# Weight-block sums of the seven-product matrix multiplication: added on GpSimd in every tile, or added once, kept in DRAM and loaded

### Which function is being tuned?

```python
def rmsnorm(x, w):
    return x * jax.lax.rsqrt(jnp.mean(x * x, axis=-1, keepdims=True) + EPS) * w
def global_latent_attn(x, wq, w_kv_down, w_k_up, w_v_up, wo):   # causal, 16 heads of 64, 4 KV heads
    q = split_heads(x @ wq, H)
    latent = x @ w_kv_down
    k = split_heads(latent @ w_k_up, KVH)
    v = split_heads(latent @ w_v_up, KVH)
    q, k = (rope(q, BASE_G), rope(k, BASE_G))
    q, k = (qk_norm(q), qk_norm(k))
    k, v = (repeat_kv(k), repeat_kv(v))
    return merge_heads(sdpa(q, k, v, causal)) @ wo
def local_gqa_attn(x, wq, wk, wv, wo):                          # the same without latent, window of 256
    ...
def _L0_attn_ref(hidden, ...):
    x = hidden
    x = x + global_latent_attn(rmsnorm(x, norm1_w), g_wq, g_kv_down, g_k_up, g_v_up, g_wo)
    x = x + local_gqa_attn(rmsnorm(x, norm2_w), l_wq, l_wk, l_wv, l_wo)
    return x
x = L0_attn_hidden                        # (8, 2048, 1024) float32
xn = _layernorm(x, axis=-1)
s = _L0_attn_ref(xn, ...)
g = _silu(_L0_ffn_ref(xn, ...))           # gate, up, down with quantised weights and activations, inner size 4096
x = x + s * g
```

### What does the change do?

Each sum is made by POOL in the first tile only (groups g below 9); after the addition it is stored to a DRAM tensor `sums` of 9 x 4 x 128 x 512 floats. In the other three tiles POOL issues a DMA load of the stored sum into the same quarter of `acc` instead of adding. The single semaphore of the sums becomes one per quarter for additions (`sw0..3`), loads (`sv0..3`) and stores (`sd0..3`). The host lays the weight slices out block by block, with the block that only the sums need last, and the later tiles load the first 1536 of 2048 columns of those slices. The first units of the first local layer wait until the last stores have read `acc`.

```diff
@@ -30,6 +30,9 @@
 PAIR_HEADS = [(0, 4), (8, 12), (1, 5), (9, 13), (2, 6), (10, 14), (3, 7), (11, 15)]
 
 
+BLOCK_ORDER = ((0, 0), (1, 0), (1, 1), (0, 1))
+
+
 def _even_odd(heads):
 
     ev = np.concatenate([64 * heads[i] + np.arange(0, 64, 2) for i in (0, 2, 1, 3)])
@@ -49,14 +52,21 @@
     return w[:, cols].reshape(n, 128, -1).transpose(1, 0, 2).reshape(128, -1)
 
 
+def _block_rows(w, cols):
+
+    a = w[:, cols].reshape(2, 4, 128, 2, 128)
+    return np.concatenate([a[h, :, :, b].transpose(1, 0, 2).reshape(128, 512) for h, b in BLOCK_ORDER], axis=1)
+
+
 def weight_slices(wq, wk, wv, wo, up):
 
     allc = np.arange(256)
-    q = [_slice_rows(wq, _even_odd([i, 4 + i, 8 + i, 12 + i])) for i in range(4)]
+    rows_of_in, rows_of_out = (_slice_rows, _block_rows) if up is not None else (_block_rows, _slice_rows)
+    q = [rows_of_in(wq, _even_odd([i, 4 + i, 8 + i, 12 + i])) for i in range(4)]
     rows = np.concatenate([64 * h + np.arange(64) for pair in PAIR_HEADS for h in pair])
-    o = [_slice_rows(wo[rows], np.arange(256 * j, 256 * j + 256)) for j in range(4)]
+    o = [rows_of_out(wo[rows], np.arange(256 * j, 256 * j + 256)) for j in range(4)]
     if up is None:
-        return np.stack([_slice_rows(wk, _even_odd(range(4)))] + q + [_slice_rows(wv, allc)] + o)
+        return np.stack([_block_rows(wk, _even_odd(range(4)))] + q + [_slice_rows(wv, allc)] + o)
     else:
         u = np.concatenate([wk[:, _even_odd(range(4))], wv], axis=1)
         u = _slice_rows(u, np.arange(512))
@@ -603,7 +613,14 @@
 
 PRODUCT = counts_of("pp")
 READ = {key: c + 1 for c, key in enumerate(key for key in PRODUCT if key[1] in (P6, P2, P7, P3))}
-WEIGHT_SUM = counts_of("sw")
+
+
+def wait_weight_sum(e, k, g, c):
+
+    if g < 9:
+        e.wait_ge(k.sem["sw%d" % c], g + 1)
+    else:
+        e.wait_ge(k.sem["sv%d" % c], 16 * (g - 8))
 
 
 def product(g, c):
@@ -719,9 +736,10 @@
     return k.acc[:, c * 512:c * 512 + 512]
 
 
-def w_blocks(k, w):
-
-    return wslice(k, w).rearrange("p (h k b n) -> p h k b n", h=2, k=4, b=2)
+def w_block(k, w, h, b):
+
+    c = BLOCK_ORDER.index((h, b)) * 512
+    return wslice(k, w)[:, c:c + 512].rearrange("p (k n) -> p k n", k=4)
 
 
 def halves(ap, a=0, n=TW):
@@ -812,7 +830,9 @@
 def load_slice(e, k, w):
     if w >= 3:
         wait_slice_end(e, k, w - 3)
-    e.dma_start(out=wslice(k, w), in_=k.wsl[w % 20]).then_inc(k.sem["wl%d" % (w % 3)], 16)
+    n, j = w // 10, w % 10
+    used = 1536 if n > 1 and (j < 5 if n % 2 else j > 5) else 2048
+    e.dma_start(out=wslice(k, w)[:, 0:used], in_=k.wsl[w % 20, :, 0:used]).then_inc(k.sem["wl%d" % (w % 3)], 16)
 
 
 def sync_attention(e, k, ev):
@@ -1001,7 +1021,8 @@
     m, p = k.sem, PRODUCTS[c]
     out, t, layer = step_of(g)[1], n // 2, n % 2
     w = slice_of_group(g)
-    A, X, first = w_blocks(k, w), token_blocks(source(k, n, out)), g % 9 in (0, 4)
+    A11, A12, A22 = w_block(k, w, 0, 0), w_block(k, w, 1, 0), w_block(k, w, 1, 1)
+    X, first = token_blocks(source(k, n, out)), g % 9 in (0, 4)
     phase = 8 * n
     if c == 0:
         e.wait_ge(m["wl%d" % (w % 3)], 16 * (w // 3 + 1))
@@ -1012,16 +1033,16 @@
             e.wait_ge(m["cx"], g - 2)
         if first:
             e.wait_ge(m["ao"] if out else m["w"], 8 * n + 4 if out else 4 * n + 2)
-        lhs, rhs = [A[:, 0, a, 0, :] for a in range(4)], [X[:, a, 0, :] for a in range(4)]
+        lhs, rhs = [A11[:, a, :] for a in range(4)], [X[:, a, 0, :] for a in range(4)]
     elif p == "P5":
         if g > 1:
             e.wait_ge(m["cc"], READ[(g - 2, P7)])
-        e.wait_ge(m["sw"], WEIGHT_SUM[(g, 0)])
+        wait_weight_sum(e, k, g, 0)
         if first:
             e.wait_ge(m["tx"], phase + 2)
         lhs, rhs = sum_blocks(k, n, out, 0, 0)
     elif p == "P6":
-        e.wait_ge(m["sw"], WEIGHT_SUM[(g, 1)])
+        wait_weight_sum(e, k, g, 1)
         e.wait_ge(m["sa"], g + 1)
         if first:
             e.wait_ge(m["tx"], phase + 6)
@@ -1033,22 +1054,22 @@
             e.wait_ge(m["ao"] if out else m["w"], 8 * n + 8 if out else 4 * n + 4)
             if out:
                 wait_free(e, k, USE[("den of", 8 * n + 7)])
-        lhs, rhs = [A[:, 1, a, 0, :] for a in range(4)], [X[:, a + 4, 0, :] for a in range(4)]
+        lhs, rhs = [A12[:, a, :] for a in range(4)], [X[:, a + 4, 0, :] for a in range(4)]
     elif p == "P7":
-        e.wait_ge(m["sw"], WEIGHT_SUM[(g, 2)])
+        wait_weight_sum(e, k, g, 2)
         e.wait_ge(m["sb"], g + 1)
         if first:
             e.wait_ge(m["tx"], phase + 7)
         lhs, rhs = sum_blocks(k, n, out, 2, 2)
     elif p == "P3":
-        e.wait_ge(m["sw"], WEIGHT_SUM[(g, 3)])
+        wait_weight_sum(e, k, g, 3)
         e.wait_ge(m["cc"], READ[(g, P2)])
         lhs, rhs = [w_sum(k, 3)[:, a * 128:a * 128 + 128] for a in range(4)], [X[:, a + 4, 1, :] for a in range(4)]
     else:
         e.wait_ge(m["sc"], g + 1)
         if first:
             e.wait_ge(m["tx"], phase + 8)
-        lhs = [A[:, 1, a, 1, :] for a in range(4)]
+        lhs = [A22[:, a, :] for a in range(4)]
         rhs = [t_sum(k, n, out, 3)[:, a * 256:a * 256 + 256] for a in range(4)]
     dst = {"P5": half_z, "P2": half_y, "P3": half_w}.get(p, half_x)(k, g)
     for a in range(4):
@@ -1191,6 +1212,9 @@
             wait_free(e, k, USE[("S", n, i.i)])
         if i.ci == 1 and i.g >= 2:
             wait_full(e, k, USE[("den of", i.g - 2)])
+        if n == 1 and i.ci == 0 and i.g < 10:
+            for c in (0, 1) if i.g % 2 == 0 else (2, 3):
+                e.wait_ge(m["sd%d" % c], 16 * 9)
         for bs, first, second in i.sums:
             out = blocks(acc)[:, :, bs, :]
             if first is None:
@@ -1477,26 +1501,33 @@
 def gpsimd_weight_sum(e, k, g, c):
 
     m, n, w = k.sem, step_of(g)[0], slice_of_group(g)
-    A = w_blocks(k, w)
-    A11, A12, A21, A22 = A[:, 0, :, 0, :], A[:, 1, :, 0, :], A[:, 0, :, 1, :], A[:, 1, :, 1, :]
-    s1, s2, s3, s4 = (w_sum(k, a).rearrange("p (k n) -> p k n", k=4) for a in range(4))
-    if c == 0:
-        e.wait_ge(m["wl%d" % (w % 3)], 16 * (w // 3 + 1))
     if g % 9 == 0:
         wait_full(e, k, USE[("den of", 8 * n + (6 if c < 2 else 7))])
     else:
         e.wait_ge(m["pr"], product(g - 1, (P5, P6, P7, P3)[c]))
+    if g >= 9:
+        e.wait_ge(m["sd%d" % c], 16 * (g % 9 + 1))
+        e.dma_start(out=w_sum(k, c), in_=k.sums[g % 9, c]).then_inc(m["sv%d" % c], 16)
+        return
+    A11, A12, A21, A22 = (w_block(k, w, h, b) for h, b in ((0, 0), (1, 0), (0, 1), (1, 1)))
+    s1, s2, s3, s4 = (w_sum(k, a).rearrange("p (k n) -> p k n", k=4) for a in range(4))
     if c == 0:
-        e.drain()
-        e.tensor_tensor(s1, A21, A22, ALU.add).then_inc(m["sw"], 1)
+        e.wait_ge(m["wl%d" % (w % 3)], 16 * (w // 3 + 1))
+    if g:
+        e.wait_ge(m["sd%d" % c], 16 * g)
+    if c == 0:
+        e.drain()
+        e.tensor_tensor(s1, A21, A22, ALU.add).then_inc(m["sw0"], 1)
     if c == 1:
         e.drain()
-        e.tensor_tensor(s2, s1, A11, ALU.subtract).then_inc(m["sw"], 1)
+        e.tensor_tensor(s2, s1, A11, ALU.subtract).then_inc(m["sw1"], 1)
     if c == 2:
-        e.tensor_tensor(s3, A11, A21, ALU.subtract).then_inc(m["sw"], 1)
+        e.tensor_tensor(s3, A11, A21, ALU.subtract).then_inc(m["sw2"], 1)
     if c == 3:
         e.drain()
-        e.tensor_tensor(s4, A12, s2, ALU.subtract).then_inc(m["sw"], 1)
+        e.tensor_tensor(s4, A12, s2, ALU.subtract).then_inc(m["sw3"], 1)
+    e.wait_ge(m["sw%d" % c], g + 1)
+    e.dma_start(out=k.sums[g, c], in_=w_sum(k, c)).then_inc(m["sd%d" % c], 16)
 
 
 RND = 12582912.0
@@ -1854,7 +1885,7 @@
 SEMS = (
     "tabm tab0 tabs cst xl0 xl1 xl2 xl3 lsq lns lmm var rs ms r rT xn xn_st w xsq xss "
     "wl0 wl1 wl2 cs full0 full1 full2 free0 free1 free2 "
-    "pr cy sa sb sc cc cx sw tx latd axf axd "
+    "pr cy sa sb sc cc cx sw0 sw1 sw2 sw3 sv0 sv1 sv2 sv3 sd0 sd1 sd2 sd3 tx latd axf axd "
     "sq sqs rot ss lss rn qn qf0 qf1 mk acc pv rec ao sst "
     "wf0 wf1 wpd wst0 wst1 wsd0 wsd1 wsum "
     "xf abs abm am2 dg1 dg2 qz gl0 gl1 gl2 gl3 sil hr "
@@ -1886,6 +1917,7 @@
     k.outL = din("outL", [NT, 128, NC * TW], kind="ExternalOutput")
     k.xn_scr = nc.dram_tensor("xn_scr", [128, NT, NC * TW], F32).ap()
     k.s_scr = nc.dram_tensor("s_scr", [128, NT, NC * TW], F32).ap()
+    k.sums = nc.dram_tensor("sums", [9, 4, 128, 512], F32).ap()
     k.qgu = nc.dram_tensor("qgu", [16, 128, 4096], F8).ap()
     k.qdn = nc.dram_tensor("qdn", [4, 128, 8192], F8).ap()
     k.sem = {name: stack.enter_context(nc.semaphore(name)) for name in SEMS}
```

### What does the profiler show before the change?

One profiled execution on the slowest core, in us unless ns is written; L12 is line 12 of the kernel. 1 busy time (PEld: TensorE's weight loads), 2 busy tenths in 40 slices (PEclk: granted clock), 3 DMA queues, 4 the chain that ended last, 5 costly groups with the idle time before them and its releaser, 6 DMA issues.

```text
span 2631.6 us, 35837 instructions; the slowest of 8 cores (2621.1 to 2631.6 us)
## 1 busy us (share of the span) xinstructions
PE 2538.1 (96%) x11036; PEld 1315.2 (50%) x11036; DVE 1768.7 (67%) x2120; ACT 996.6 (38%) x1331; POOL 257.8 (10%) x229
## 2 busy tenths in 40 slices
PE   6998999999999999999999999989999999999998
PEld 2467744337764433387544333576444444444443
DVE  3565753565674289967765999768667886767664
ACT  2553443574353255522612655323413231312300
POOL 0024100004300000142000000241000000000001
PEclk8999999999999999999999999999999999999999
DMA  6534625424444533234265333335162224335134
GB/s 189 143 88 149 207 90 188 137 89 149 146 139 137 167 117 103 88 113 138 89 213 160 110 91 91 94 107 180 45 220 73 97 77 148 128 113 167 56 98 143
DMA packets 96632, 334.17 MB, mean 127 GB/s; under 512 B 14400, under 2 KB 27328, under 8 KB 83648
## 3 DMA queue, kind: packets, MB, share of 16 engines
q1 hardware_dynamic: 83904, 289.46, 35.1%
q0 software_dynamic: 11536, 41.95, 4.6%
q10 hardware_dynamic: 1008, 0.47, 0.1%
HBM read 273.10 MB, written 37.75 MB: 118 GB/s over the span
## 4 chain that ended last, share of the span: by engine, by line
PE 81%; DVE 7%; DVEq 5%; issue 3%; ACT 2%; DMA 2%; POOL 0%; SPq 0%; ACTq 0%; POOLq 0%
PE ps L1628 15%; PE ps L960 12%; PE ps L1055 11%; PE ps L983 11%; PE ps L901 10%; PE ps L933 8%; PE ps L1650 7%; PE ps L922 3%; PE ps L991 2%; DMA wring<-wsl 1%; DVEq L1772 1%; PE ps L947 1%; DVEq L1234 1%; ACT P L1410 1%; DVE acc_t L1198 1%
## 5 line engine op out<-in xcount | busy, mean ns | idle before, releaser
L1410 ACT ACTIVATE P<-ps,consts 128x1024 f32<-128x1024 f32 (+1 forms) x448 | 399.1, 944 | 161.9 <-PE ps L960 130.5
L1628 PE MATMUL ps<-z,gu 128*128 128x512 f16 x2048 | 444.3, 379 | 3.5 <-DVE prod L1767 3.5
L960 PE MATMUL ps<-QA,K 64*128 64x512 f32 (+3 forms) x1984 | 373.7, 498 | 9.4 <-ACT P L1410 9.4
L983 PE MATMUL ps<-P,V 128*64 128x512 f32 (+3 forms) x1984 | 360.7, 488 | 8.5 <-DVE P L1185 6.0
L1628 PEld LDWEIGHTS ps<-z,gu 128*128 128x128 fp8e4 x2048 | 200.1, 98 | 246.7 <-issue 8.0
L1198 DVE TENSOR_TENSOR acc_t<-acc_t,P 128x1024 f32<-128x1024 f32 (+2 forms) x320 | 305.7, 955 | 12.9 <-DVE acc_t L1198 0.9
L901 PE MATMUL ps<-X,wring 128*128 128x512 f32 x640 | 281.2, 598 | 8.8 <-ACT X L1357 8.8
L960 PEld LDWEIGHTS ps<-QA,K 64*128 64x128 f32 x1984 | 168.7, 186 | 223.5 <-issue 212.3
L983 PEld LDWEIGHTS ps<-P,V 128*64 128x64 f32 x1984 | 122.7, 136 | 221.9 <-issue 201.5
L933 PE MATMUL ps<-QA,wring 128*128 128x512 f32 x512 | 221.6, 593 | 0.0
L1055 PE MATMUL ps<-P,acc_t 128*128 128x256 f32 x864 | 202.9, 383 | 11.5 <-POOL acc_t L1494 7.0
(11 more groups left out here) (183 smaller groups left out, 2803.3 us busy)
## 6 DMA issues: line engine op xcount, KB each, us to landing
wring<-wsl SPq DMA_DIRECT2D x80, 1024.0 KB, 6.7
wf<-wgu SPq DMA_DIRECT2D x128, 512.0 KB, 4.1
wf<-wdn SPq DMA_DIRECT2D x64, 512.0 KB, 4.7
gu<-qgu SPq DMA_DIRECT2D x64, 512.0 KB, 3.3
QA<-rot SPq DMA_DIRECT2D x256, 64.0 KB, 2.0
dnw<-qdn SPq DMA_DIRECT2D x16, 1024.0 KB, 5.2
X<-xL SPq DMA_DIRECT2D x16, 512.0 KB, 10.6
xn_scr<-X POOLq DMA_DIRECT2D x16, 512.0 KB, 3.5
```

Of the source, the lines that this page charges most:

```text
L960: mm = e.matmul(bank(k, u, h)[:, q0:q0 + N], kt, q, start=True, stop=True)
L983: mm = e.matmul(acc_bank(k, i.p % 2)[64 * h:64 * h + 64, q0:q0 + N], v, p_of(k, i)[:, h * TW + q0:h * TW + q0 + N], start=i.opens and x == ...
L1410: e.activation(queries(p_of(k, i), i), queries(slot(k, u), i), AF.Exp, bias=c_[:, 0:1], scale=0.125).then_inc(m["free%d" % slot_of(u)], 1)
L1628: mm = e.matmul(bank(k, u, b), k.gu[:, o:o + 128], z[:, kc * TW:(kc + 1) * TW], start=kc == 0, stop=kc == NC - 1)
```

### What were the times without the change?

| | before |
|---|---|
| time, median of 3 (lowest, highest) | 2633.58 us (2632.33, 2635.11) |
| profiled execution, its own time | 2633.11 us |
| its span, slowest core (core 6) | 2631.6 us |
| span of the cores | 2621.1 to 2631.6 us |
| busy: PE, DVE, ACT, POOL | 2538.1, 1768.7, 996.6, 257.8 us |
| DMA | 334.17 MB, mean 127 GB/s |

### What was predicted before the run?

PE was taken to set the time in the changed stretch, with the additions mostly hidden behind its products. The terms, losses from loads and clock against gains from slices and DVE, summed to about +4: 2637.5 us, range 2624 to 2651.

### What happened to the run time?

Run time went up by 2.6%.

The changed kernel takes 2699.87 us, the median of 8 runs (2697.43 to 2706.07), against 2633.58 us. The ratio to the kernel before is 1.0257, with a 95% interval of 1.0243 to 1.0271: 2.6% slower, about 66 us.

What follows compares the result with a forecast made beforehand.

Steps and rivals of the forecast that it cites:

- the likeliest case: Whole kernel: a time within 0.2% of the kernel before, chance 0.40, against 0.24 for faster and 0.36 for slower.
- the sign: Whole kernel: the terms summed to about +4 us, that is, slower than the kernel before.
- the first tile's stores cost 0 to +2: First tile, where the sums are stored: the stores add 0 to +2 us to the kernel.
- The clock behind the waits: Product after PE's longer wait for a sum: it may run slower, up to 1.7 us a tile, +5 in all.
- The loads of the later tiles: Three later tiles, one PE wait each: a 256 KB load takes 2.3 to 3.5 us; +3 to +6 in all.
- 0 to +1 a tile: Second group's first sum, wanted about one product and a denominator after its buffer comes free: 0 to +1 us a tile.
- The slices: Later tiles' slices shrink from 1024 to 768 KB, but four sums per group share the DMA engines: -4 to +3 us.
- DVE: DVE's additions out of SBUF get shorter without POOL additions beside them: perhaps 1 us back a tile, -3 us.

### Why was the prediction wrong?

I forecast 2637.5 us, 2624 to 2651, and the time is 2699.87 us, 62 us more. The forecast lay 4 us above the kernel before, and the kernel did become slower, but the likeliest case, a change within 0.2% (0.40), did not come, and what made it slower, the stores of the first tile, stood in the sum at 0 to +2 us; that the sign agrees is luck.

**The main cause.** GpSimd executes a `drain` ahead of three of the four additions of a group. In the first tile of the changed kernel each addition is followed by a store that GpSimd itself issues, and the drain ahead of the next addition does not end before that store has landed: 25 of 26 such additions start 0.13 to 0.26 us after the landing. With no DMA of its own on the way GpSimd is idle for 0.16 us around a drain; behind the stores the drain costs what is left of their 2.3 to 10.3 us. TensorE then waits for the late sums: 49.6 us of waits for additions in the first tile (20.2, 16.1, 12.9 and 0.4) against 1.7 before, and the nine groups of that tile take 204.4 us instead of 141.4. The change cost 66.3 us. With the first tile's drains alone left out, all stores and loads kept, the kernel took 12.5 us more than the kernel before (2731.57 against 2719.03 us on another chip, which all these experiments used and on which the changed kernel itself was not run; 12.3 us when repeated). With stores and drains but no loads at all it took 52.0 us more; the same kernel without the first tile's drains took 3.8 us less, in a single run. A plain wait on the store's semaphore in place of each drain took 62.0 us more, about as the drains do, and with the drains kept but the stores issued by the sync engine's queue it was 16.5 us more.

**The step that failed: "the first tile's stores cost 0 to +2".** The term had no reason beside it, and the drain that stands ahead of the next addition was in no sentence of the prediction. The nine groups of the first tile measured +63.0 us. It was in the diff: the drain of the fourth sum stands three lines above the new DMA on the same engine. Without the drains the stores are nearly free, as the 3.8 us less suggest.

**The clock behind the waits.** I had allowed up to 1.7 us in each of the three later tiles for a product that runs slower after PE was idle. That held: the product behind the longest wait for a load took 5.22 and 5.38 us in the third and fourth tile where it took 3.69 before, and was unchanged in the second. Most of the effect lies in the first tile, for which I had allowed nothing. Granted clock, changed kernel, core 2, over a product that follows 9.49 us of idle PE and over a product some 8 us later (the column after POOL's is the clock, as a share of full speed):

```profile
253.30:256.70 3.40, 3.40 (x8) 2.77 (x9) 0.00 (x0) 0.00 (x0) 1.21 (x2) 0.50 0.20 77
261.50:263.30 1.80, 1.80 (x9) 1.29 (x7) 0.53 (x2) 1.05 (x2) 0.00 (x0) 1.00 0.60 112
```

The first is at 1.2 GHz, the second at 2.4. In the nine groups of the first tile PE's busy time grew from 131.9 to 153.4 us for the same 590 matmuls, as the mean granted clock fell from 0.99 to 0.85, and its idle time from 9.5 to 50.9 us; so of the 63 us there about 22 are the clock and 41 are waiting.

**The loads of the later tiles.** I took 2.3 to 3.5 us for a load of 256 KB and a wait longer by 1 to 2 us at the one product that follows its predecessor's sum directly. The load that this product needs took 3.0 to 3.1 us in each of the three tiles (the median of all 108 is 4.1), and the product waits 3.88, 3.85 and 3.93 us instead of 1.73, 1.81 and 1.73:

```profile
739.05 3.69 PE L1076 MATMUL ps<-P,acc_t 128*128 128x256 f32 x16 [3.88 <-DMA acc_t<-sums]
```

The mechanism and nearly the size were right: +6.4 us for the three against +3 to +6. Other products wait for loads too, 0.4 to 0.8 us each and 3.8 us in all, where I had allowed 0 to +1 a tile. The nine groups of the three later tiles together are +5.0 us (+5.5, +2.0, -2.5), and the middles of my terms for them add up to +5.0. On the slower chip of the experiments the kernels with and without loads lie 16.3 us apart; there the nine groups of the later tiles take 14.7 us longer with the loads on one core and 7.5 on another, and 14.1 and 5.1 us of that are PE's busy time at a lower granted clock. Between 5 and 16 us the price of the loads stays open. The Trainium skill says in "DMA: Bandwidth & Descriptors", section "Anatomy of one DMA — SWDGE (gpsimd) path", that a DMA issued from GpSimd has a fixed cost of about 2.0 us, mostly the confirmation that the last byte has landed; an estimate by its fit is 2.6 us for 256 KB. The trace has 2.3 us for the quickest store, and 4.1 for the median load, with slices and quantiser loads on the way, so the measured landings lie on both sides of it, and the measured ones decide.

**The slices.** I took -4 to +3 us for slices of 768 KB. They land 6.4 us after their issue, where slices of 1024 KB took 6.7 before. In the second tile's groups the DMA engines move 200 GB/s instead of 154, and the slices that still have 1024 KB take 7.8 us there instead of 7.1, so the loads of sums beside them are the likely reason that so little was gained; no run isolates it. PE waits 7.3 us for slices in the second tile, against 4.4 before, so this term was a loss there; in the fourth, where it waited 3.7 us before, the wait is gone. The two nearly cancel, inside my range.

**DVE.** I took -3 us. In the nine groups of the three later tiles PE waited 11.7 us for DVE before and 3.2 after, while DVE's busy time fell by 58 us over the kernel. By the waits this term was under-sized, and so was that for the loads on the other side: the two make up for each other, and that the later tiles came so near the forecast is in part luck. No run isolates what the shorter waits were worth in time. The 1.75 and 0.69 us from which I took the term belong to two different instructions of DVE; a GpSimd addition did run beside the first, from 611.35 us for 1.38.

With +1 for the stores the middles of all terms add up to +6, not to the +4 of the forecast; beside 62 us this is of no weight.

### What carries over to other kernels?

Before moving a DMA to an engine, read what that engine does next. A drain behind an issue turned a transfer that nobody needed yet into a wait for its landing; where the order of two additions is already kept by a semaphore, as here, the drain can go (12.5 us above the kernel before, where waiting for each store cost 62.0), and otherwise another engine's queue can issue the store (16.5 us). And an addition of 1.3 us that mostly hides behind the products was not worth replacing by a load that takes 3.0 us at the one place where it does not hide.

### What did the runs show of the hardware that I had not expected?

- A drain of GpSimd waited for the landing of a store that GpSimd had issued: idle before the addition of 1.9 us behind stores that land in 2.3, 4.57 behind 4.9, 9.90 behind 10.3. The idle time was 0.16 us when the store on the same buffer was issued by the sync engine's queue.
- A store of 256 KB took 2.3 us at best and 10.3 us when a slice of 1024 KB and a table of 512 KB were issued 0.5 and 0.1 us ahead of it, on another queue.
- The issue of a DMA occupied GpSimd for 0.55 to 0.56 us; with 36 of them in the first tile and no drains, PE's waits for additions there were 1.7 us in one run and 3.8 in the other.
